# A non-local block followed by self-attention on eight cores: the bias of g added behind the attention, the softmax shifts turned in another PSUM slot, and own x split at earlier chunks

## The diff under test

- Splits of own x: block 0 is split behind chunk 16 (before: 19), block 1 behind chunk 18 (21), block 2 behind chunk 22 (23). The loads are issued where they were.
- Bias of g: the eight bias activations are gone. The weights of a query sum to one, so the bias is multiplied with the output weights once (two one-column matmuls) and goes into the output's bias column.
- g is turned sooner: PE turns it from the pooled tile, mostly one projection step earlier, and pooled g has a ring of four.
- Shifts: turned by a matmul with an identity of the fast type, and for query blocks 1 to 3 into the slot of the block's last energies, behind an attention step; the next energies of that slot wait until ScalarE has copied the rows. One copy on VectorE is gone. The shift of block 3 is made one step later.
- Some orders change: theta and phi splits, energies of block 9 and the last row maximum.

```diff
 X_LOADS = {20: 0, 22: 1, 24: 2, 26: 3, 27: 4, 28: 5, 30: 6, 31: 7}
-X_SPLITS = {19: (0,), 21: (1,), 23: (2,), 27: (3,), 29: (4,), 30: (5,), 31: (6, 7)}
+X_SPLITS = {16: (0,), 18: (1,), 22: (2,), 27: (3,), 29: (4,), 30: (5,), 31: (6, 7)}
...
 def shift_step(m):
 
-    return TL * m + TL + 1 - AHEAD
+    return TL * m + TL + 1 - AHEAD + (m == NT - 1)
...
         lnden, shift = sb("lnden", [P, TL]), sb("shift", [P, TL])
-        shift_r, shift2 = sb("shift_r", [P, TL], F32R), sb("shift2", [P, TL, 2])
+        shift2 = sb("shift2", [P, TL, 2], F32R)
...
         def shift_bank(m):
 
-            return psum[:, B_STEP] if m == 0 else psum[:, B_STEP + 1]
+            return psum[:, B_STEP] if m == 0 else slot(TL * m + TL - 1)[:, 0]
...
+
+        def turned_at(i):
+
+            return {3: (0,), 5: (1, 2)}.get(i, (PROJECTIONS[i - 1][1],) if i > 5 else ())
...
+                if n == LATE_SPLITS:
+                    nc.scalar.copy(ident_r[:], ident[:]).then_inc(ident_set, 1)
...
-            def bias_g(p):
-                act.wait_ge(g_raw, p + 1)
-                if p == 0:
-                    act.wait_ge(bias_ev, 2)
-                if p >= GPRING:
-
-                    act.wait_ge(gt_mm, p - GPRING + 1)
-                nc.scalar.activation(gpool[:, p % GPRING], graw[:, p % 2], ACT.Identity, bias=smc(S_BG)).then_inc(g_bias, 1)
+            def output_bias_out():
+
+                act.wait_ge(out_bias_mm, 1)
+                act.wait_ge(out_bias_part, 1)
+                for m in range(KT):
+                    ins = nc.scalar.activation(smc(S_FB + m), psum[:, 1, OUT_BIAS_AT + m:OUT_BIAS_AT + m + 1], ACT.Identity, bias=smc(S_GB + m))
+                ins.then_inc(out_bias_ev, 1)
...
             def turned_g_hi(p):
                 act.wait_ge(gt_mm, p + 1)
...
+                elif (kind, p) == ("tp", 1):
+                    phi_high(1)
+                    weight_g_hi()
                     theta_hi(1)
-                elif (kind, p) == ("tp", 1):
-                    weight_g_hi()
-                    phi_high(1)
-                    theta_hi(2)
                     phi_second_rows(1)
                     far_keys_high()
+                    theta_hi(2)
                 else:
                     if (kind, p) == WEIGHT_X_STEP:
                         weight_x_hi()
                         theta_hi(3)
-                    bias_g(p)
-                if g_at(i - 2) is not None:
-                    turned_g_hi(g_at(i - 2))
+                        output_bias_out()
+                for turned in turned_at(i):
+                    turned_g_hi(turned)
...
-            turned_g_hi(NC - 2)
...
                     attn_hi_last()
                 if s < NS:
                     exponent2(s)
-                if s + AHEAD - 1 < NE:
-                    exponent1(s + AHEAD - 1)
                 if shift_of(s) is not None:
                     shift_row(shift_of(s))
+                if s + AHEAD < NE:
+                    exponent1(s + AHEAD - 1)
+                if s + AHEAD == NE + 1:
+                    exponent1(NE - 1)
...
             def turn_g(p):
 
-                pe.wait_ge(g_bias, p + 1)
-                nc.tensor.transpose(psum[:, g_bank(p), 0:P], gpool[:, p % GPRING], ident[:]).then_inc(gt_mm, 1)
+                pe.wait_ge(g_raw, p + 1)
+                nc.tensor.transpose(psum[:, g_bank(p), 0:P], graw[:, p % GPRING], ident[:]).then_inc(gt_mm, 1)
...
+            def output_bias_product():
...
+                for m in range(KT):
+                    ins = nc.tensor.matmul(psum[:, 1, OUT_BIAS_AT + m:OUT_BIAS_AT + m + 1], gwo[:, m * P:(m + 1) * P], smc(S_BG), start=True, stop=True)
+                ins.then_inc(out_bias_mm, 1)
...
                     pe.wait_ge(wx_lo, 1)
-                    pe.wait_ge(bias_ev, 2)
+                    pe.wait_ge(out_bias_ev, 1)
                 if e >= SLOTS:
 
                     pe.wait_ge(ex1, e - SLOTS + 1)
+                if shift_of(e - AHEAD) is not None:
+
+                    pe.wait_ge(sh_row, shift_of(e - AHEAD) + 1)
...
             def turn_shift(m):
...
-                    pe.wait_ge(ex2, 2 * (shift_step(m) + 1))
+                    pe.wait_ge(ex1, TL * m + TL)
                 for r in range(TL):
-                    ins = nc.tensor.transpose(shift_bank(m)[0:2, r * P:(r + 1) * P], shift2[:, r], ident[:])
+                    ins = nc.tensor.matmul(shift_bank(m)[0:2, r * P:(r + 1) * P], shift2[:, r], ident_r[:], start=True, stop=True)
                 ins.then_inc(sh_mm, 1)
...
             def energies2(s):
...
                         pe.wait_ge(ex2, 2 * (s - 1) + jj + 1)
-                    if jj == 1 and s >= 1 and shift_of(s - 1) is not None:
-
-                        pe.wait_ge(sh_row, shift_of(s - 1) + 1)
...
                     ins = split_product(o_bank(t), gT[:, 0, 2 * q + jj], gT[:, 1, 2 * q + jj],
                                         pT[:, s % PRING, 0, jj], pT[:, s % PRING, 1, jj],
                                         q == 0 and jj == 0, q == TL - 1 and jj == 1)
+                    if jj == 0 and s + LAG == LAG + 1:
+                        energies1(LAG + AHEAD)
                 ins.then_inc(pv_mm, 1)
...
-                if g_at(i - 2) is not None:
-                    turn_g(g_at(i - 2))
+                for turned in turned_at(i):
+                    turn_g(turned)
+                if (kind, p) == WEIGHT_X_STEP:
+                    output_bias_product()
+                for e in blocks_at(i):
+                    energies1(e)
                 if (kind, p) == PROJECTIONS[-1]:
                     turn_shift(0)
-                for e in blocks_at(i):
-                    energies1(e)
-            turn_g(NC - 2)
             turn_g(NC - 1)
...
                     nc.tensor.matmul(o_bank(1), woh[:, 0:P], y_t[:, 0, 0], start=True, stop=True)
-                if s + AHEAD < NE and s <= LAG:
+                if s < LAG:
                     energies1(s + AHEAD)
                 if s == NS - 2:
                     for h, m in ((0, 0), (0, 1), (1, 0)):
                         x1_last(h, m)
                 if LAG <= s < NS + LAG:
                     attend(s - LAG)
-                if s + AHEAD < NE and s > LAG:
+                if shift_of(s) is not None:
+                    turn_shift(shift_of(s))
+                if s + AHEAD < NE and s > LAG and shift_of(s) is None:
                     energies1(s + AHEAD)
                 if s == NS + LAG - 1:
                     x1_last(1, 1)
-                if shift_of(s) is not None:
-                    turn_shift(shift_of(s))
                 if q == 0 and 1 <= t < NT:
                     convolve(t - 1, 0)
+                if s + AHEAD < NE and s > LAG and shift_of(s) is not None:
+                    energies1(s + AHEAD)
                 if q == 2 and 1 <= t < NT:
                     convolve(t - 1, 1)
...
+            def output_bias():
+                then(ts(smc(S_GB, KT), vc[:, V_BO:V_BO + KT], vc[:, V_G:V_G + 1], None, ALU.mult))
+                tt(smc(S_GB, KT), smc(S_D, KT), smc(S_GB, KT), ALU.add).then_inc(out_bias_part, 1)
...
             def pool_g(p):
...
-                if p >= 2:
-
-                    dve.wait_ge(g_bias, p - 1)
-                nc.vector.tensor_reduce(pool_grid(graw[:, p % 2]), pooled(psum[:, g_bank(p)]), AX.XY, ALU.max).then_inc(g_raw, 1)
+                if p >= GPRING:
+
+                    dve.wait_ge(gt_mm, p - GPRING + 1)
+                nc.vector.tensor_reduce(pool_grid(graw[:, p % GPRING]), pooled(psum[:, g_bank(p)]), AX.XY, ALU.max).then_inc(g_raw, 1)
...
...
                 tt(shift[:], nmax[:, m % 2], lnden[:], ALU.subtract).then_inc(sh_all, 1)
                 dve.wait_ge(sh_all, m + 1)
-                cp(shift_r[:], shift[:]).then_inc(sh_hi, 1)
+                if m >= 1:
+
+                    dve.wait_ge(sh_mm, m)
+                cp(shift2[:, :, 0], shift[:]).then_inc(sh_hi, 1)
                 dve.wait_ge(sh_hi, m + 1)
-                if m >= 1:
-
-                    dve.wait_ge(sh_mm, m)
-                cp(shift2[:, :, 0], shift_r[:])
-                tt(shift2[:, :, 1], shift[:], shift_r[:], ALU.subtract).then_inc(sh_two, 1)
+                tt(shift2[:, :, 1], shift[:], shift2[:, :, 0], ALU.subtract).then_inc(sh_two, 1)
...
                     make_shift(0)
-                if g_at(i - 3) is not None:
-                    split_g(g_at(i - 3))
+                for turned in turned_at(i - 1):
+                    split_g(turned)
                 if (kind, p) == ("tp", 0):
+                    output_bias()
                     weight_sum(0, slice(DV, W1))
                     theta_phi_bias()
...
                     theta_lo(0)
                     phi_low(0)
                     weight_sum(1, slice(0, DV))
+                    phi_low(1)
+                    weight_g_lo()
+                    pool_far_keys()
                     theta_lo(1)
-                    weight_g_lo()
-                    phi_low(1)
```

(43 more changed lines are left out.)

## The program it belongs to

```python
# x: (4, 256, 64, 64), n = 4096 positions
# layer 0: non-local block, linear attention, batch norm over all four images
f  = einsum('bni,bim->bnm', theta_x, phi_x) / n
y  = einsum('bnm,bmi->bni', f, g_x)
wy = einsum('ci,bihw->bchw', w_w, y) + w_b
x  = batch_norm(wy) + x
# layer 1: softmax attention of 4096 positions over 1024 pooled keys
theta = conv1x1(x, theta_w, theta_b)
phi   = maxpool2(conv1x1(x, phi_w, phi_b))
g     = maxpool2(conv1x1(x, g_w, g_b))
attention = softmax(einsum('nid,ndj->nij', theta, phi))
out = conv1x1(einsum('ncj,nij->nci', g, attention), out_w, out_b)
return gamma * out + x
```

## Baseline

| What | Value |
|---|---|
| Time, median of 3 runs | 181.55 us |
| Profiled execution, its own time | 181.38 us |
| Profiled execution, span of the slowest core (core 4) | 179.5 us |
| Spans of the eight cores | 178.3 to 179.5 us |
| PE busy, share of the span | 169.2 us, 94% |
| DVE busy | 131.5 us, 73% |
| ACT busy | 108.1 us, 60% |
| HBM read | 24.32 MB, 147 GB/s over the span |

### One profiled run, no edit

The page is one execution under the profiler, slowest core; times in us unless marked ns, Lnnn a source line. Parts: engine busy times, 40 slices in busy tenths (PEclk is TensorE's granted clock), DMA queues, the critical chain, the costliest instruction groups (busy, mean ns, idle before and its releaser), DMA issues.

```text
span 179.5 us, 2952 instructions; the slowest of 8 cores (178.3 to 179.5 us)
## 1 busy us (share of the span) xinstructions
PE 169.2 (94%) x1096; PEld 144.4 (80%) x1096; DVE 131.5 (73%) x223; ACT 108.1 (60%) x189; POOL 31.1 (17%) x63
## 2 busy tenths in 40 slices
PE   6789999999999989999999998996989999899992
PEld 2689999999999989999884656783568787688992
DVE  1177857746976699779537789998897999767563
ACT  5166555245916694295448396788998976545210
POOL 2000000000000000000020155000545633653400
PEclk9969999999999999999999999999999999999999
DMA  6899999999999999500583011000000001111013
GB/s 131 226 345 322 277 342 345 311 320 274 320 318 331 299 329 284 199 4 0 135 211 121 4 29 38 0 0 2 5 0 2 0 0 62 58 58 58 37 70 131
DMA packets 11807, 26.91 MB, mean 150 GB/s; under 512 B 1488, under 2 KB 3216, under 8 KB 11792
## 3 DMA queue, kind: packets, MB, share of 16 engines
q1 hardware_dynamic: 11792, 26.72, 47.5%
HBM read 24.32 MB, written 2.10 MB: 147 GB/s over the span
## 4 chain that ended last, share of the span: by engine, by line
PE 66%; DVE 22%; DMA 4%; ACT 4%; issue 2%; SPq 0%; DVEq 0%; ACTq 0%
PE psum L702 11%; PE psum L703 8%; PE psum L704 8%; DVE nmax L1305 7%; PE psum L682 5%; PE psum L683 5%; PE psum L684 5%; DVE pT L1322 5%; PE psum L705 4%; DMA in_ring<-in_xT 4%; PE psum L963 3%; PE psum L734 2%; DVE graw L1292 2%; PE psum L812 2%; PE psum L739 2%
## 5 line engine op out<-in xcount | busy, mean ns | idle before, releaser
L702 PE MATMUL psum<-xT 128*128 128x258 f32 x128 | 44.6, 349 | 2.4 <-DVE xT L1164 1.8
L1167 DVE TENSOR_TENSOR xT<-in_ring,xT 128x1024 fp32r<-128x1024 f32 x29 | 35.2, 1222 | 12.3 <-ACT xT L513 12.3
L703 PE MATMUL psum<-xT 128*128 128x258 f32 x128 | 37.1, 290 | 0.0
L704 PE MATMUL psum<-xT 128*128 128x258 f32 x128 | 37.0, 289 | 0.0
L513 ACT CAST xT<-in_ring 128x1024 fp32r<-128x1024 f32 x29 | 30.2, 1052 | 8.1 <-DMA in_ring<-in_xT 8.1
L705 PE MATMUL psum<-xT 128*128 128x130 f32 x128 | 29.3, 229 | 0.0
L702 PEld LDWEIGHTS psum<-xT 128*128 128x128 f32 x128 | 25.2, 197 | 4.3 <-DVE xT L1164 2.0
L452 POOL TENSOR_SCALAR pT<-expT 128x1024 fp32r<-128x1024 f32 x16 | 21.8, 1362 | 37.9 <-ACT expT L620 37.9
L703 PEld LDWEIGHTS psum<-xT 128*128 128x128 f32 x128 | 25.5, 199 | 0.1
L704 PEld LDWEIGHTS psum<-xT 128*128 128x128 f32 x128 | 25.1, 196 | 0.0
L705 PEld LDWEIGHTS psum<-xT 128*128 128x128 f32 x128 | 25.0, 195 | 0.0
(11 more groups left out here) (190 smaller groups left out, 310.7 us busy)
## 6 DMA issues: line engine op xcount, KB each, us to landing
in_ring<-in_xT SPq DMA_DIRECT2D x29, 512.0 KB, 13.2
x_own<-in_x SPq DMA_DIRECT2D x8, 256.0 KB, 13.8
xl<-in_x SPq DMA_DIRECT2D x8, 256.0 KB, 13.0
x_plain<-in_x SPq DMA_DIRECT2D x8, 256.0 KB, 6.5
in_ring<-in_xT SPq DMA_DIRECT2D x6, 256.0 KB, 6.8
out_y<-x_own SPq DMA_DIRECT2D x6, 256.0 KB, 2.5
out_y<-x_own SPq DMA_DIRECT2D x4, 128.0 KB, 2.0
wgtT<-in_wgtT SPq DMA_DIRECT2D x1, 256.0 KB, 12.4
```

The source lines that it names most:

```text
L702: nc.tensor.matmul(gram_bank(b, GRAM_C)[:, 0:SYMW], own[:, 0:P], own[:, 0:SYMW], start=first, stop=last)
L703: nc.tensor.matmul(gram_bank(b, GRAM_A)[:, 0:SYMW], low[:, 0:P], own[:, 0:SYMW], start=first, stop=False)
L704: nc.tensor.matmul(gram_bank(b, GRAM_B)[:, 0:SYMW], low[:, P:2 * P], own[:, 0:SYMW], start=first, stop=last)
L1167: tt(xT_lo(n), xt_in[:, n % XRING], xT_hi(n), ALU.subtract).then_inc(tr_lo, 1)
```

## A guess before measuring

TensorE was taken to bound the Gram stage up to about 85 us and projections and attention behind 106 us, where VectorE is nearly as full. Sum: 181.5 + 5 - 2 = 184.5 us, range 181.0 to 187.5.

## Timing with the edit

Change in run time: +4.1%.

| What | Before | After |
|---|---|---|
| Time, median | 181.56 us | 188.87 us |
| Ratio to before, 95% interval | | 1.0412 [1.0357, 1.0468] |
| Span of the slowest core in the profile | 179.5 us | 186.6 us |

The change makes the kernel 4.1% slower, 7.3 us. The medians are of four executions each; one of before, a slow one of 199.84 us, is left out of the ratio.

The account below looks back on a forecast made before the run.

Parts of the forecast that it names:

- a loss of 5 in the Gram stage: Gram stage, up to about 85 us: TensorE idles 3.6 us for chunk 17, VectorE's order adds 1 to 2; most stays.
- the gain of 2 us: Projections and attention: shorter shift turns, one copy off the chain, fewer ScalarE activations and g turned sooner win about 2 us.
- ScalarE waits for the load, and TensorE for ScalarE: Gram stage, chunk 17: ScalarE stands 3 to 5 us for block 0, complete at 45 to 47; TensorE idles 3.6 us.
- VectorE's order costs 1 to 2 us more behind that wait: Gram stage: VectorE has image results ahead of chunk 18 and block 1's split ahead of chunk 19, 1 to 2 us more.
- TensorE does not make up for it: Gram stage: TensorE is dense behind the idle time, so most of some 5 us was expected to stay.
- the delayed energies of block 9: Attention: block 9's later energies were said to hold VectorE a little, within a gain of about 2 us.

## Looking back

### Why the prediction had the direction right and the size wrong

The prediction was slower by 3 us, 184.5 us, from a loss of 5 in the Gram stage, which sums over the four images, and a gain of 2 in projections and attention. Measured were 188.87 us, 7.3 us slower, outside the range of 181.0 to 187.5. Both terms were too favourable. On core 4 of the profiles the Gram stage lost 6.6 us (7.3 from the first to the fourth image's copy of z, a step that ScalarE takes once for each image, less 0.7 ahead of the first), and projections and attention lost 0.4 (1.5 won, 1.9 lost). So the step that failed is the gain of 2 us, which was not there in sum, and the loss in the Gram stage, right in its mechanism, was sized too small.

The main cause of the measured loss is the split of block 0, the first eighth of the core's own image, behind chunk 16 of the stream. ScalarE works its program in order, and it reaches that split before the block's load has landed: it waited idle 6.28 us on core 4, with the cast of chunk 17, which TensorE needed, behind the split. With only the three splits moved, the kernel before took 188.65 us beside 182.53 us, ratio 1.0324; with only the splits moved back, the changed kernel fell from a ratio of 1.0412 to 1.0094; with block 0 alone moved, the stretch from the first to the fourth image's copy of z took a median of 58.3 us, as with all three (58.5), and 51.6 us with none. The Trainium skill, page "PSUM — Partial Sum Buffer", section "Engine vs sequencer instructions", says that ScalarE's and VectorE's queues keep strict order. The trace agrees, as ScalarE waited 6.28 us at the split of block 0 with the cast of chunk 17 behind it.

That it is the wait and not the split's own work is read from the traces, as no run issued the load earlier. Before, the low part of chunk 17 was ready 2.15 us ahead of its product (44.22 and 46.37 us); the split's own work is 1.05 us on ScalarE and 1.23 on VectorE. By these rows an estimate is that without the wait TensorE would have lost about 0.1 us there.

Point by point:

- ScalarE waits for the load, and TensorE for ScalarE: right. The prediction had the block complete at 45 to 47 us, ScalarE idle for 3 to 5 us, and TensorE for 3.6. On core 4 ScalarE was idle 6.28 us and TensorE 5.24; over the eight cores it was 4.8 to 6.6 and 3.8 to 5.6 us. The window was drawn too early: the block is complete when its second half lands, and in the trace before that half was issued at 33.1 us and took 14.1, so that it landed at 47.2, at the window's end. After, it took 14.68 and landed at 47.54, and the copy of z ahead of the split was 0.7 us earlier.
- VectorE's order costs 1 to 2 us more behind that wait: right in kind, and too small. On core 4 the next image product came 8.1 us later after the copy of z than before (17.4 us less 9.3), 2.7 us more than the 5.4 by which chunk 17 came later. Two causes share these 2.7 us: VectorE's order, and the granted clock, which was 0.50 for some 6 us behind TensorE's idle time. The prediction did not name the clock. With nine products put into the gap the clock stayed at 1.00 on seven cores and the stretch from the first to the fourth image's copy of z did not get shorter (median 58.1 us, 58.0 without them), as VectorE then set the pace; with block 0 alone moved, VectorE was done at 59.0 us on core 4 and the slowed TensorE came at 60.6.
- TensorE does not make up for it: nearly right. On core 4 7.3 of the 8.1 us were left at the fourth image.
- The gain of 2 us: this step failed. It ran two parts together. Projections and the join ahead of the first attention step won 1.5 us, of which 0.8 were left by the second step. The attention steps lost 1.9 us. The prediction had the delayed energies of block 9, from which VectorE takes that block's row maximum, hold VectorE "a little". Issued behind the turn of the second shift, they kept VectorE idle for 1.53 us ahead of the split of the weights; that split then took 2.05 us instead of 1.21, and TensorE waited 1.65 us for it. With only the splits of own x moved back the ratio was 1.0094, and with this shift also put back in its old bank 0.9951; the attention steps then took 44.2 us, where they took 45.4 in the changed kernel and 43.4 before. So 1.2 of the 1.9 us are shown to come with this shift; most of the rest is lost between the first and the second step, and its cause is open. The shift's turn did get shorter, to 0.24 us, and its copy left the chain, but by the starts of the steps that won 0.75 us at the fourth step and lost 1.9 us two steps on.

### What to carry to other kernels

A wait for a load in an engine's in-order stream is a wait for all that follows it there: before work is moved ahead in such a stream, compare the instant at which the engine will get there with the landing of the last part of the data, on the worst core that a trace shows. When a wait is taken off one engine by issuing a product later, look which other in-order engine has the reader of that product ahead of urgent work. Several delays behind one idle stretch can hide each other, so the run that takes away one of them and changes nothing does not show that it was absent. And where the clock of single cores can fall elsewhere in the kernel, compare the stretch in question core by core, as the time of the slowest core mixes the two.

### What the runs showed of the hardware

An idle time of TensorE of 5.24 us in the Gram stage was followed by a granted clock of 0.50 on core 4 from 52 to 56 us, with 0.53 in the 2 us ahead of that and 0.77 in the 2 us behind. With 4.07 us of products put into that gap and 1.83 us idle (core 0) the clock stayed at 1.00; on core 4 of the same run, with 2.19 us idle, it fell to 0.50 in 54 to 56 us. In the attention two waits of 1.67 us on core 0, in the changed kernel and in the one with the splits of own x moved back, were alike, and the clock fell only behind the second; the case does not show why.

VectorE's split of the weights took 2.05 us where GpSimd's cast of 1.04 us ran beside it, having begun 0.07 us earlier, and 1.21 us where the split began first, at 145.91 us; there the cast took 1.94 us. The Trainium skill, page "SBUF — State Buffer", section "SBUF: two separate sides", describes an exclusive lock on the ports that the two engines share: of a VectorE operation with two inputs in SBUF and a GpSimd operation that reads SBUF, the later waits for the whole of the other. The trace agrees: 1.04 and 1.21 less 0.07 make 2.18, near the 2.05 measured, and 1.21 and 1.04 less 0.18 make 2.07, near 1.94.
